# Skipping the scatter of unused expert slots by a bound on the row index, with the scatter issued ahead of the gather

**Profile.** The page is one execution under the profiler, slowest core; times in us unless marked ns, Lnnn a source line. Parts: engine busy times, 40 slices in busy tenths (PEclk is TensorE's granted clock), DMA queues, the critical chain, the costliest instruction groups (busy, mean ns, idle before and its releaser), DMA issues.

```text
span 2641.3 us, 37432 instructions; the slowest of 8 cores (2615.0 to 2641.3 us)
## 1 busy us (share of the span) xinstructions
PE 2506.5 (95%) x12906; PEld 1172.6 (44%) x12906; DVE 1086.2 (41%) x1765; ACT 783.3 (30%) x1242; POOL 466.8 (18%) x718
## 2 busy tenths in 40 slices
PE   4999999999999999999999999999999899999775
PEld 2444444444444444444444444444444455444321
DVE  5476666676111513314124242341331441255356
ACT  3455555554210110201102011011120344444322
POOL 2011111000100110101102011020110344355334
PEclk9999999999999999999999999999999999999886
DMA  9598888611964597796997989876685756699887
GB/s 180 100 142 124 142 141 141 113 58 61 251 178 175 195 248 222 221 229 212 217 239 236 204 236 212 227 259 238 229 265 207 236 178 178 207 298 299 251 287 262
DMA packets 152516, 534.65 MB, mean 202 GB/s; under 512 B 15623, under 2 KB 63367, under 8 KB 121232
## 3 DMA queue, kind: packets, MB, share of 16 engines
q1 hardware_dynamic: 64656, 354.14, 42.7%
q0 software_dynamic: 87392, 176.02, 33.3%
q10 hardware_dynamic: 288, 2.10, 0.2%
HBM read 471.76 MB, written 160.43 MB: 239 GB/s over the span
## 4 chain that ended last, share of the span: by engine, by line
PE 85%; DMA 8%; issue 2%; DVE 1%; another core or an unknown queue 1%; POOL 1%; ACT 1%; SPq 1%; DVEq 0%; POOLq 0%; ACTq 0%
PE pp L951 33%; PE pp L975 16%; PE pp L890 9%; PE pp L846 8%; PE pp L1079 4%; PE pp L857 4%; PE pp L1054 4%; DMA scr_y<-yev,DST 3%; PE pp L783 1%; DMA yb2L<-scr_y 1%; PE pp L865 1%; PE pp L1027 1%; PE pp L1036 1%; DMA ring<-scr_w 1%
## 5 line engine op out<-in xcount | busy, mean ns | idle before, releaser
L951 PE MATMUL pp<-h2Tin,ring 128*128 128x512 bf16 x4096 | 891.7, 380 | 10.0 <-DMA ring<-scr_w 9.1
L951 PEld LDWEIGHTS pp<-h2Tin,ring 128*128 128x128 bf16 x4096 | 401.1, 98 | 495.5 <-issue 18.1
L1595 ACT ACTIVATE slu<-pp 128x512 f32<-128x512 f32 x256 | 152.8, 597 | 1041.9 <-PE pp L951 1041.4
L975 PE MATMUL pp<-ring,gT 128*128 128x512 bf16 x2048 | 443.4, 379 | 0.0
L1393 DVE TENSOR_TENSOR gT<-slu,pp 128x512 bf16<-128x512 f32 x256 | 175.9, 687 | 578.2 <-PE pp L951 564.4
L975 PEld LDWEIGHTS pp<-ring,gT 128*128 128x128 bf16 x2048 | 199.7, 98 | 239.8
L1405 DVE TENSOR_TENSOR zb<-zb,pp 128x512 f32<-128x512 f32 x64 | 44.0, 687 | 374.3 <-PE pp L975 374.3
L1079 PE MATMUL pp<-page,hgT 128*128 x624 | 154.7, 393 | 27.7 <-ACT yev L1623 18.4
L691 POOL TENSOR_SCALAR rz<-mvz 128x1 f32<-128x1 f32 x32 | 7.1, 221 | 919.0 <-DVE mvz L1236 918.9
L1054 PE MATMUL pp<-page,xgT 128*128 x624 | 149.2, 382 | 0.0
L846 PE MATMUL pp<-hT,WdV 128*128 128x512 bf16 x512 | 122.0, 381 | 2.6 <-ACT hT L1501 2.6
(11 more groups left out here) (209 smaller groups left out, 2593.8 us busy)
## 6 DMA issues: line engine op xcount, KB each, us to landing
ring<-scr_w SPq DMA_DIRECT2D x192, 1024.0 KB, 9.1
xr<-x SPq DMA_DIRECT2D x32, 512.0 KB, 9.1
scr_mix<-xr SPq DMA_DIRECT2D x32, 512.0 KB, 4.2
zb<-scr_mix POOLq DMA_DIRECT2D x32, 512.0 KB, 13.9
xb<-x POOLq DMA_DIRECT2D x32, 512.0 KB, 8.0
scr_e<-W POOLq DMA_DIRECT2D x16, 1024.0 KB, 71.7
scr_x<-zb POOLq DMA_DIRECT2D x32, 512.0 KB, 6.9
page<-scr_e SPq DMA_DIRECT2D x16, 1024.0 KB, 7.0
```

What stands on the lines that cost most here:

```text
L951: i = pe.matmul(bank(2 * (fc % 2) + kind), wv[:, kc, (fc % 4) * P:(fc % 4 + 1) * P], src[:, kc, :], start=(kc == 0), stop=(kc == DC - 1))
L975: i = pe.matmul(bank(4 + tt), gT[:, 8 * q + fc, tt * P:(tt + 1) * P], wv[:, fc, :], start=(q == 0 and fc == 0), stop=(q == 3 and fc == 7))
L1595: s.activation(slu[fc % 2][:], bank(2 * (fc % 2)), AF.Silu).then_inc(silu_ready, 1)
```

**Old kernel.**

| | us |
|---|---|
| time, median of 3 (lowest to highest) | 2635.63 (2634.61 to 2638.12) |
| the profiled execution: its own time | 2642.85 |
| its span (slowest of 8 cores; all: 2615.0 to 2641.3) | 2641.3 |
| PE busy | 2506.5 (95%) |
| POOL busy | 466.8 (18%) |
| L738 scatter, x78, busy on POOL | 81.9 (1051 ns each) |

**Task.**

```python
x = x + layernorm(attn_ref(layernorm(x), ...))          # conv, gated scan, memory, SwiGLU
# second layer, on xn = layernorm(x)
scores = sigmoid(xn @ gate_W) * route_scale
topk_scores, topk_idx = top_k(scores, 2)
topk_w = topk_scores / topk_scores.sum(-1, keepdims=True)
h = gelu(einsum('bsd,edh->bseh', xn, W1) + b1)
y = einsum('bseh,ehd->bsed', h, W2) + b2
expert_out = einsum('bse,bsed->bsd', gate_full, y)      # gate_full: topk_w at the chosen experts, else 0
shared = gelu(xn @ Ws1 + bs1) @ Ws2 + bs2
x = x + layernorm(expert_out + shared)
```

**Modification.**

`scr_y` loses the rows of the unused slots. The scatter gets a bound, the last real row 2T - 1 in a register, and an index above it is skipped without an error. In each turn GpSimd issues the scatter of turn n - 2 first and then the gather of turn n + 4; before it was the other way round. The indices `DST`, the semaphores and all else stay.

```diff
-    scr_y = [scratch(f"scr_y{s}", [2 * T + TJ * P, D], F32) for s in range(NSEQ)]
+    scr_y = [scratch(f"scr_y{s}", [2 * T, D], F32) for s in range(NSEQ)]
...
+            last_row = pool.to_reg(2 * T - 1)
+
             def scatter_y(n):
...
                 pool.indirect_dma_start(
                     out=scr_y[s], out_offset=bass.IndirectOffsetOnAxis(ap=DST[s][:, n % TJ:n % TJ + 1], axis=0),
-                    in_=yev[n % 2][:], in_offset=None).then_inc(y_st[n % 2], 16)
+                    in_=yev[n % 2][:], in_offset=None, bounds_check=last_row, oob_is_err=False).then_inc(y_st[n % 2], 16)
...
             for n in range(NJ):
+                if n >= 2:
+                    scatter_y(n - 2)
                 if n + NXG < NJ:
                     gather_x(n + NXG)
-                if n >= 2:
-                    scatter_y(n - 2)
                 i, odd = (n - SUM_AT) // 2, (n - SUM_AT) % 2
```

**Effect.** The kernel needs nearly the same time, 0.4% less.

The changed kernel takes 2626.93 us (median of 11 runs, 2624.85 to 2637.83) against 2638.12 us of 11 runs of the kernel before. The ratio is 0.996, with a 95% interval of 0.9947 to 0.9974: 10.6 us less (0.004 x 2638.12), between 7 and 14. Some executions of either kernel take longer, with a lower granted clock of TensorE on the cores of a die (0.81 instead of 0.98 in one of 3102.45 us of the kernel before), and every ratio here leaves them out.

What follows compares the result with a forecast made beforehand. The scatter's landing was taken to bound the second sequence's turns, and the transfers what follows. 7 us at the end plus 4 us in the turns made 11 off 2635.6, 2624.6; predicted 2625 us, between 2608 and 2641.

Steps and rivals of the forecast that it cites:

- The order: In each turn, the new order moves the gather one turn behind; scatters and gathers still alternate, so it was counted as nothing.
- The end: Last scatters empty: last copy spared its 10.09 us wait, second sequence's sums load some 10 us earlier; 7 us counted.
- The turns: Second sequence's turns: partly filled tiles and freed transfers take a tenth to a sixth off 36 us of scatter waits, 4 us.
- The tail: From the release of the last sums' loads on, transfers set the pace, busy 0.96 of the time at 306 GB/s.
- The way to the other side: Gathers at 14.42 us overrun their shortened lead by 1 us in 30 turns: 30 us added, 2655 us; slower 0.13.

**Why the prediction came out right, and which of its steps did not.**

The time was forecast 11 us below before and came 10.6 us below (7 to 14); the sum holds, but its terms were sized wrongly in part, and that the total fits so well is in part luck: all 11 us were forecast from the rows left out, and leaving out the rows without the new order gave 5.0 us.

**The cause.** The rows of the unused slots are no longer written. With the bound alone, in the old order, the kernel took 0.9981 of before (0.9968 to 0.9995), 5.0 us less. As far as the intervals tell, most of that comes from the end of the second sequence: with only its last four scatters bounded it took 0.9985 (0.9975 to 0.9996), 4.0 us less, and there the time from the last turn to the loads of the last sums fell from 26.0 to 22.9 us in the mean of the cores. Bounding the first sequence alone gave 0.9993 (0.9979 to 1.0007), nothing that can be told; no sums share the transfers there. So about half of the 10.6 us is shown to come from the rows left out; whether the rest is the order's or the spread of the measurements is open.

**The order.** It was counted as nothing. Alone it gave 0.999 (0.9978 to 1.0003), at most some 6 us and perhaps none. The bound's 5.0 and the order's 2.6 us add up to 7.6, and a second measurement of the whole change gave 0.9972 (0.993 to 1.0015), 7.4 us. Between that and the 10.6 us first measured the intervals do not decide. In all four profiled executions with the new order the turns 39 to 75 took 207.5 to 210.4 us, in the five with the old order that still scatter every used row 212.9 to 218.6, and some 3 us of it were given back in the last turns and the step behind them. How the order does this was not tried.

**The end: 7 us counted, some 3 to 4 measured.** The step that failed is that "with the last scatters empty, the last copy does not wait its 10.09 us". The last copy is ScalarE's copy of the last turn's result to `yev`, and it waits for the scatter of the turn two before. The last four scatters do leave out 246 to 512 of their 512 rows, nearly three tiles in the mean, as was expected; the copy still waits 5.71 to 9.40 us on the eight cores (5.70 to 10.13 before), also on the two where that scatter has no row left to write, 7.88 and 6.98 us. An empty row remains a packet, and on the profiled core these packets were not moved while two loads of 1 MB, issued at the same moment by ScalarE, ran: for some 5 us only the loads' packets are seen, then all queues' in equal numbers. With these loads issued behind the last copy, that copy stopped waiting on five of eight cores, one of them with a full scatter of 128 rows, which landed in 4.3 us. It went on waiting, 3.6 to 4.0 us, on three whose scatter has 0 to 10 rows and where SyncE issues a load of 1 MB at the same moment. So the wait was one for the transfers beside the scatter, and not for its rows.

Moving the loads did not bring the gain either, as the next scatter, an empty one, then stood behind the loads and took 6.06 to 10.23 us from its issue to the loads that it releases, instead of 2.12 to 2.36. What the missing rows did save in the mean of the cores is 1.6 us of the last landing (3.79 to 2.17) and 1.1 us of the copy's wait (8.80 to 7.72); the load of the shared expert's input beside it took 11.5 us instead of 12.9. The loads of the last sums came 10.9 us sooner in the mean of the cores, as forecast, but only 2.2 us of that arose between the last turn and the loads; 5.9 us arose within the turns, and 2.7 us lay ahead of them, in stages that the change does not touch.

The Trainium skill says in DMA: Bandwidth & Descriptors, section "Queues, rings and completion order", that each DMA engine takes turns between the queues that have work, a whole packet at a time, and that such a packet is typically some 9 to 17 descriptors. The trace agrees as to the turns where three queues ran together, with 35 of the profile's packets each in one microsecond. No run shows how many rows of a load make one packet in the skill's sense, nor whether such turns alone kept the scatter's queue still in the 5 us before: that stays open.

**The turns: 4 us counted.** Leaving out 9.15 MB under the sums shortened the turns there by 8 to 12 us, so 0.9 to 1.3 us for each MB, and ScalarE's waits for the scatter fell with it from 28.6 to 19.9 us in the mean of the cores. So the mechanism, fewer bytes and shorter waits for the landing, was right. The bound leaves out some 2.2 MB before the last four turns, an estimated 2 to 3 us where 4 were counted; with the bound alone these waits fell to 24.2 us, but the turns themselves were shorter by no more than single executions differ. The size is thus only estimated.

**The tail.** That the transfers set the pace behind the turns, so that an earlier start is kept in full, was right: from the first load to the end all kernels took 122.5 to 124.0 us, whatever came before, but for the one in which ScalarE's two loads were issued later (127.2).

**The way to the other side** was a gather that comes too late by its shorter lead, 30 us. It did not come: the waits of the profiled core of the changed kernel (who waited for what: us, times, longest) hold one such, of 1.5 us, the longest on any of its cores.

```profile
ACT yev L1626 <- DMA scr_y<-yev,DST: 20.9, 6, 7.0
DVE yb L1433 <- DMA yb<-scr_y: 19.7, 2, 14.0
...
PE pp L1039 <- DMA xg<-scr_xn,TOK: 1.5, 1, 1.5
```

**What to carry to other kernels.**

Count a skipped row as a row without bytes, not as a row that is gone: its landing still has to pass the transfers that run beside it. Here an empty scatter kept a copy waiting beside a load of 1 MB, and a full one without such a load did not. So look in the DMA view for what is issued at the same moment before you take a wait off the sum. Price saved bytes by a kernel that leaves out many more of them in the same stretch, since a few MB here are worth less than the spread of single executions. And when a sum comes out right, still run its terms apart: here the end was worth about half of what was counted, and a term counted as nothing may have made up for it.

**What the runs showed of the hardware.**

A scatter with a bound on its index sends as many packets as one without: 87392 on the software queue in both cases, with 1792 more of them under 512 B. Such a packet takes some 9 ns of an engine (2.0% of the 16 us that 16 engines have in one, for 35 packets), one of 4 KB 159 ns (34.8%) and one of 8 KB 300 ns (65.7%). Yet what was issued at the same moment weighed more than the bytes. An empty scatter released the loads behind it 2.16 us after its issue, once ScalarE's loads had landed, and only after 9.06 us where it was issued behind 2 MB of them; a full one of 128 rows landed in 4.3 us where no load was issued within 1.8 us of it. The bound costs GpSimd little: 1033 to 1081 ns for an issue on the eight cores, against 1004 to 1051.
